# The shared expert's down product placed behind the routed loop, and a reordered entry into the second attention

**Profiler page.** The page is one execution under the profiler, slowest core; times in us unless marked ns, Lnnn a source line. Parts: engine busy times, 40 slices in busy tenths (PEclk is TensorE's granted clock), DMA queues, the critical chain, the costliest instruction groups (busy, mean ns, idle before and its releaser), DMA issues.

```text
span 156.5 us, 4264 instructions
## 1 busy us (share of the span) xinstructions
PE 141.8 (91%) x1549; PEld 98.7 (63%) x1549; DVE 116.6 (75%) x335; ACT 92.7 (59%) x211; POOL 80.6 (52%) x99
## 2 busy tenths in 40 slices
PE   7969899999999979899998997599999889989992
PEld 2255367787774436799998962256778567534792
DVE  0499987889686699597778648968999995629371
ACT  3177988986824642355655035776678596677520
POOL 7186976564567663636666704376876521300000
PEclk9999999999999999999999999959999999999999
DMA  3999999996611114451100040000000000000012
GB/s 125 301 414 408 312 261 247 246 232 145 162 31 35 39 53 94 89 117 34 45 25 14 5 123 17 0 0 4 0 6 0 4 0 0 4 0 0 0 50 84
DMA packets 20821, 14.59 MB, mean 93 GB/s; under 512 B 4645, under 2 KB 19495, under 8 KB 20546
## 3 DMA queue, kind: packets, MB, share of 16 engines
q1 hardware_dynamic: 19490, 12.73, 32.0%
q0 software_dynamic: 736, 1.07, 2.2%
q10 hardware_dynamic: 576, 0.53, 1.0%
HBM read 7.87 MB, written 6.91 MB: 94 GB/s over the span
## 4 chain that ended last, share of the span: by engine, by line
PE 45%; DVE 17%; issue 14%; ACT 12%; POOL 7%; DMA 3%; POOLq 1%; DVEq 0%; ACTq 0%
PE pair L1101 21%; PE bank L1101 17%; POOL routed_rows L451 5%; PE bank L1194 5%; ACT big L595 3%; ACT Pe L590 2%; DVE Sa L811 2%; POOL rstd L335 2%; DVE Sa L788 2%; DVE st L744 1%; ACT xn L492 1%; DMA big<-routed_rows 1%; DVE big L995 1%; DMA routed_rows<-big 1%; DVE mv L749 1%
## 5 line engine op out<-in xcount | busy, mean ns | idle before, releaser
L361 POOL TENSOR_TENSOR Sx<-Sa,mx 128x512 f32<-128x512 f32 x21 | 22.0, 1047 | 13.5 <-DVE mx L813 6.1
L335 POOL TENSOR_TENSOR rstd<-ve,nhalf 128x2 f32<-128x2 f32 x16 | 11.7, 730 | 24.9 <-DVE ve L752 24.7
L595 ACT ACTIVATE big<-bank 128x512 f32<-128x512 f32 x32 | 18.0, 596 | 5.3 <-PE bank L1194 5.3
L590 ACT ACTIVATE Pe<-Sx 128x512 f32<-128x512 f32 x32 | 19.7, 632 | 2.0 <-POOL Sx L361 1.6
L1194 PE MATMUL bank<-cst,Pe 128*128 128x128 f32 x128 | 18.9, 284 | 1.1 <-ACT Pe L590 0.9
L451 POOL DMA_INDIRECT routed_rows<-big x15 | 14.6, 973 | 9.7 <-issue 5.1
L1194 PEld LDWEIGHTS bank<-cst,Pe 128*128 128x128 f32 x128 | 14.2, 143 | 7.3 <-issue 4.0
L1101 PE MATMUL bank<-Vx,big 128*64 128x18 f32 x448 | 15.6, 212 | 2.0 <-ACT big L595 2.0
L1101 PEld LDWEIGHTS bank<-Vx,big 128*64 128x64 f32 x448 | 14.2, 138 | 4.9 <-ACT big L595 4.7
L492 ACT ACTIVATE xn<-xr,nmr,rstd 128x128 f32<-128x128 f32 x22 | 10.0, 488 | 5.6 <-DVE nmr L758 5.6
L1101 PE MATMUL pair<-Kx,QT 32*64 32x256 f32 x256 | 12.5, 418 | 0.6 <-DVE Sa L811 0.4
(11 more groups left out here) (175 smaller groups left out, 324.1 us busy)
## 6 DMA issues: line engine op xcount, KB each, us to landing
sorted_rows<-empty SPq DMA_DIRECT2D x1, 4752.0 KB, 28.5
wgu<-rgu SPq DMA_DIRECT2D x1, 2048.0 KB, 11.2
wdn<-rdn SPq DMA_DIRECT2D x1, 1024.0 KB, 13.7
big<-sorted_rows SPq DMA_DIRECT2D x15, 66.0 KB, 2.1
ctxT<-ctx_in SPq DMA_DIRECT2D x2, 256.0 KB, 4.4
xr<-x_in SPq DMA_DIRECT2D x2, 256.0 KB, 5.0
wf<-ffn SPq DMA_DIRECT2D x1, 512.0 KB, 5.2
out<-xr SPq DMA_DIRECT2D x4, 128.0 KB, 1.8
```

What stands on the lines that cost most here:

```text
L335: pool.tensor_tensor(rstd[:, w], ve[:, w], nhalf[:, w], ALU.pow).then_inc(s_pow, 1)
L361: pool.tensor_tensor(Sx[:, hh, :].rearrange("p (h k) -> p h k", h=HH), Sa[:, (2, n % 2)[hh], :].rearrange("p (h k) -> p h k", h=HH), last_ ...
L590: act.activation(Pe[:, u % 3, :], Sx[:, hh, :], ACT.Exp).then_inc(s_exp, 1)
L595: act.activation(PT[:, 4 * hh:4 * hh + 4, cols(n, P)], bank3(T_BANK[hh], 4), ACT.Copy).then_inc(s_pt, 1)
```

**Old kernel.**

- median of 3 runs: 158.69 us (157.8 to 158.94)
- the profiled execution: 158.31 us
- its span, first to last instruction: 156.5 us
- busy PE, DVE, ACT, POOL: 91%, 75%, 59%, 52% of the span
- chain that ended last: PE 45%, DVE 17%, issue 14%, ACT 12%, POOL 7%, DMA 3%
- mean granted TensorE clock: 0.989 of full

**Computes.**

```
x = x + tanh(g_xattn[0]) * xattn0(layernorm(x), ctx)
x = x + tanh(g_ffn[0])   * (shared_swiglu(layernorm(x)) + routed_swiglu(layernorm(x)))
x = x + tanh(g_xattn[1]) * xattn1(layernorm(x), ctx, attn_bias, key_padding_mask)
x = x + tanh(g_ffn[1])   * lora_relu_ffn(layernorm(x))

shared = (silu(x @ wg.T) * (x @ wu.T)) @ wd.T
```

**Patch.** On PE, `shared_down(0)` leaves its place ahead of the routed loop. Its first half (tiles 0 and 1) goes into the loop's last turn, ahead of the last `routed_down`, and its second half stands behind the loop, ahead of `shared_down(1)`. In its old place stand three matmuls on zeros ahead of the table read, and one behind it instead of three. `pour_bias` for the second score bank moves behind `v_proj`, where it replaces three matmuls on zeros. Two matmuls on zeros are added between `xn_transpose(2, 1)` and `q_proj(1, 1)`.

On DVE, `bias_mask` moves ahead of the loop, where `shared_out(0)` stood; `mask_keys` begins one tile earlier; `shared_out(0)`, `shared_out(1)` and `mix_weights` follow behind all `mask_keys`. At the second entry `mean_rstd(2, 2)` and `unit_e(1, 0)` move into the middle of the statistics of piece 3, ahead of its mean and variance.

On ACT, the last of the four `v_evac` moves behind `normalise(2, 0)`, and `normalise(2, 2)` moves behind `score_evac(1, 0)` and `xnT_evac(2, 1)`.

```diff
@@ scalar @@
-            for c in range(CH):
-                for e in range(2):
-                    v_evac(1, c, e)
+            for e in range(2):
+                v_evac(1, 0, e)
+            v_evac(1, 1, 0)
             normalise(2, 0)
+            v_evac(1, 1, 1)
             xnT_evac(2, 0)
             normalise(2, 1)
             q_evac(0)
-            normalise(2, 2)
             act.wait_ge(s_rh, SLOT_TILES)
             for n in range(POURED):
                 score_evac(1, n)
             xnT_evac(2, 1)
+            normalise(2, 2)
             attention(1)
@@ vector @@
                 for n in range(PAIRS):
-                    unit_e(layer, n)
+                    if (layer, n) != (1, 0):
+                        unit_e(layer, n)
...
-            shared_out(0)
+            bias_mask()
             for j in range(SLOT_TILES):
...
-                if j == 1:
-                    bias_mask()
                 if j == 2:
-                    mix_weights()
-                if j == 3:
                     dve.wait_ge(s_kt, 2 * CH)
-                if j >= 3:
-                    mask_keys((j - 3) // HG, (j - 3) % HG)
-            for k in range(SLOT_TILES - 3, HG * PIECES):
+                if j >= 2:
+                    mask_keys((j - 2) // HG, (j - 2) % HG)
+            for k in range(SLOT_TILES - 2, HG * PIECES):
                 mask_keys(k // HG, k % HG)
-            shared_out(1)
+            for c in range(CH):
+                shared_out(c)
+            mix_weights()
...
-            residual2(3)
-            mean_rstd(2, 2)
+            def first_unit():
+                mean_rstd(2, 2)
+                unit_e(1, 0)
+
+            residual2(3, first_unit)
             attention(1, relu_first)
@@ tensor @@
                             xn_transpose(2, 1)
+                            keep_warm(6, 2)
                         q_proj(layer, 1)
...
                     step(3)
-                    shared_down(0)
...
-            def shared_down(c):
+            def shared_down(c, of=range(TPC)):
                 pe.wait_ge(s_shh, (2, 4)[c])
-                for i in range(TPC):
+                for i in of:
...
-                ins.then_inc(s_sdn, 1)
+                if of[-1] == TPC - 1:
+                    ins.then_inc(s_sdn, 1)
 
             attention(0, shared_up)
+            pe.wait_ge(s_kt, 2 * CH)
+            keep_warm(5, 3)
             pe.wait_ge(s_te, 1)
             pe.wait_ge(d_rgu, 16)
             pe.wait_ge(d_rdn, 16)
-            pe.wait_ge(s_kt, 2 * CH)
             first_col = table(teo, (E - 1) * 2 * D, mybir.EngineType.PE)
-            keep_warm(2, 3)
+            keep_warm(2, 1)
...
+                if j == SLOT_TILES + 2:
+                    shared_down(0, range(2))
                 if j >= 3:
                     routed_down(j - 3)
 
+            shared_down(0, range(2, TPC))
             shared_down(1)
             pe.wait_ge(s_xsT, SLOT_TILES)
-            pe.wait_ge(s_rh, SLOT_TILES)
             for n in range(POURED):
-                for hh in range(2):
-                    pour_bias(n, hh)
+                pour_bias(n, 0)
...
             v_proj(1, 1)
-            keep_warm(5, 3)
+            pe.wait_ge(s_rh, SLOT_TILES)
+            for n in range(POURED):
+                pour_bias(n, 1)
```

**After the run.** Faster: a run takes 0.58% less time than it did.

The changed kernel takes 158.13 us in the median of 20 runs (156.71 to 163.79), against 158.42 (157.69 to 161.76) of 20 runs of the kernel before on the same chip. The ratio is 0.9942, with a 95% interval from 0.9914 to 0.997: faster, but by 0.6% or some 0.9 us, less than half of the forecast 2.33 us and inside the 1% around no change. The profiled execution took 157.05 us, its span 155.2.

The account below looks back on a forecast made before the run. The prediction took PE to bound the routed loop, at 1.45 us a turn. Loop 1.03 plus second entry 1.3 made a gain of 2.33 us: 158.69 - 2.33 = 156.36, rounded 156.4, range 155.2 to 158.4.

Parts of the forecast that it names:

- The loop: Routed loop: 0.7 us from an earlier head and 0.33 from a shorter turn, 1.03 in all (bounds 0.15 and 1.25).
- a sign of being wrong: On DVE ahead of the loop: `bias_mask` taking longer than 1.4 us would show the forecast wrong.
- Neither rival at the head of the loop: DVE held off by POOL's copies (158.4 us, chance 0.06); granted clock falling at the loop's head (158.0, chance 0.10).
- The entry: Second entry: the add of pair 1 and the query copy come earlier, gain 1.3 us (bounds 0.3 and 1.7).
- its factor is there at 102.0, and the add of pair 1 starts at 102.0: Second entry on DVE: after POOL's power for piece 3 at 101.8, the add starts at 102.0 instead of 102.71.
- the rule of the shared port pair: At `bias_mask`: a two-SBUF-input DVE instruction waits for POOL's; one copy's wait would take 0.27 us off the gain.
- the entry gives little: Rival at the second entry: the later power of piece 3 decides, gain 1.03 + 0.3, 157.4 us; chance 0.12.
- DVE held off by the copies: Rival ahead of the loop: `bias_mask` gets through only behind POOL's seventh copy, gain 0.28, 158.4 us; chance 0.06.
- a fall of the clock at the head of the loop: Rival: 3.3 us at half speed costs 1.65, 158.0 us, chance 0.10; a lasting fall, 159.7 and more, chance 0.08.
- The first maximum: Second entry on DVE: starts at about 99.2 instead of 99.48 in times of before, just behind the factor of piece 2.
- With PE warm the scores of pair 2 are done by 103.6: Second entry on PE: without the clock's fall these scores come well ahead of DVE, part of the 1.3 us gain.

Follow-up runs that it names:

- the loop's part alone: Changed kernel with the second entry's order as before and five matmuls on zeros in PE's wait there: 156.53 us, ratio 0.9876; 156.51 with the clock up.
- POOL held: Changed kernel with POOL's first subtraction of layer 1 (pair 0) waiting until DVE has made the factor of piece 3: 156.16 us, ratio 0.9884.
- the three series: Runs of the kernel before, unchanged, in the three series of the experiments: 157.75 us with the clock up (20 runs), 158.42 with it fallen (25).
- the second experiment: Changed kernel with DVE making the factor of piece 3 by two instructions that each read one SBUF tensor: 156.14 us, ratio 0.9861.
- the loop's part: Changed kernel with the second entry put back as before, without matmuls on zeros there: 157.01 us, ratio 0.9924.
- the entry's part: Kernel before with the second entry's changes alone; loop, side work and poured biases as before: 158.16 us, ratio 1.0006.

**Why the prediction was right and wrong.**

**The loop was right, place by place.** The first gate and up products start 0.66 us earlier (63.14 to 62.48), forecast 0.7; the second load came later than I had it, but the first transpose came sooner: the 0.3 that I had added for moving the table's values to registers does not show, as the zeros start at 61.07, right behind the read of 1.26 from 59.8. The turn of 1.78 is 1.45. `bias_mask` takes 0.49 and 0.98 and ends at 63.77, forecast 63.75, and the first multiply is 0.29 behind it, forecast 0.3. At 1.51 it is longer than the 1.4 that I had named as a sign of being wrong, and that cost nothing. `residual2(0)` starts 1.04 earlier, forecast 1.03, behind its load, with `weff` done 0.80 before. With the clock up the loop's part alone is worth 1.24 us in the medians. Neither rival at the head of the loop came about: the add was slowed by 0.29 us in all (0.69 to 0.98), not held through seven copies, and the granted clock stayed at 1.00 from 59.80 to 62.35 though PE was busy for 1.54 of those 2.55 us.

**The entry was wrong, by one sentence:** "its factor is there at 102.0, and the add of pair 1 starts at 102.0". In the new trace's times that is 100.97. The power came 0.2 late, and the factor was done at 102.01, because I counted it at its usual 0.16 us. In both orders the factor stands behind the maximum that releases POOL's subtraction; what the new order moved is piece 3's mean and variance, and with them POOL's power. In the entry of before the power was done at 100.28, so the factor followed the maximum at once and came first, at 101.60 against 101.76. Now the power ends at 100.99, when the maximum is there already: POOL goes from the power straight to the subtraction, and the factor, which waits for the power, comes second. My working had the power done at 101.8 and the maximum at 101.7, side by side, and did not ask what POOL does next. I weighed the rule of the shared port pair at `bias_mask`, where the add was long and the copies many, and not at an instruction of 0.16 us, where it decided. I also wrote that no row shows such a DVE instruction against a POOL one that began first; the rows at 17.65 and 17.49 of before do. The price, 0.83 us, was not in the sum, nor was it what my rival "the entry gives little" named: that rival had POOL's power as the late link. Its time, 157.4, was nearer than the forecast, for another reason. That the measured 158.13 lies inside the range of 155.2 to 158.4 is luck too: its upper end stood there for DVE held off by the copies and for a fall of the clock at the head of the loop, and neither came.

**The first maximum came no sooner.** At 98.44 it is 1.04 earlier than in the earlier trace rows, which is the loop's gain and no more: it waits 0.17 for the first scores, which PE ends at 98.42. In the order of before they had ended at 98.65 + 0.69 = 99.34, so there was at most 0.14 to win, and I had given it 0.28. Piece 3's mean and variance stand behind this maximum, and that is the 0.2 by which the power came late. Together: the query copy was forecast for 105.12 and came at 106.20; with POOL held it comes at 105.36. So 0.84 of the missing 1.08 is the held factor, and 0.24 the first maximum.

**The clock was the second error.** I took the fall of the earlier trace rows as part of the kernel before, and let its end count as gain ("With PE warm the scores of pair 2 are done by 103.6"). A mean clock that fits such a fall stands in 25 of the 49 counted runs of the three series, at a cost of 158.42 - 157.75 = 0.67 us; the 20 with the clock up had nothing to win. And the change brought its own: the clock falls in 6 of 15 runs, most likely behind the new wait of 1.40, and costs 158.23 - 156.98 = 1.25, which lifts the mean of the counted runs, 157.46, above the profiled run, 157.05. Of the forecast 1.3 us for the entry, the order by itself is worth 0.4, the clock up to 0.67 in about half of the runs, and the held factor takes 0.83 and lengthens the wait, 0.57 to 1.40, that the new fall most likely stands behind.

What stays open: why the clock falls in some runs of a kernel and not in others, behind the same wait. No run here tells that, nor where it fell in the one run of six with POOL held.

**What to carry to other kernels.**

When a reorder puts a DVE instruction beside a POOL one, look at which of them starts first and whether DVE reads two tensors from SBUF, for the smallest instruction too: its price is the rest of POOL's instruction. The maximum in a line's durations shows before the change is made that such a case exists, where the mean and the median hide it. Move such a factor to a form with one tensor, or let POOL wait for it, and look up the granted clock in several runs before the end of a fall is counted as gain.

**What was not expected of the hardware.**

An instruction of 0.16 us took 0.99 and 1.00 when POOL's subtraction of 1.05 and 1.15 had begun 0.07 and 0.16 us earlier, and 0.15 or 0.16 when it began first. In layer 0 of before, `xn` by a TENSOR_SCALAR with one 128x128 tensor took 1.14 us, against 0.34 a moment earlier, beside POOL's next multiply (18.60). So one tensor does not always keep an instruction clear of POOL; the 128x1 form of the factor, in the second experiment, was clear. The Trainium skill ("SBUF — State Buffer", section "SBUF: two separate sides") counts DVE's two-port modes among those that need the pair, which would fit the 128x128 row; no run here tests it.

The add of 128x512 beside POOL's copies was slowed from 0.69 to 0.98 us and not held for all seven, and POOL paid in turn. Its copies in after, then the second group in before:

```profile
61.31 1.92 POOL L447 COPY Pe<-wgu 128x512 f32 x3 [3.27 <-issue]
63.17 1.63 POOL L447 COPY oT<-wgu 128x512 f32 x2
...
63.03 1.16 POOL L447 COPY oT<-wgu 128x512 f32 x2
```

Three copies took 1.92 in place of 1.72 and two 1.63 in place of 1.16, 0.67 more in all, about what the add takes by itself. Both would fit a pair that changes hands between POOL's instructions; no run here tests it.

A wait of PE of 1.40 or 1.57 us is followed by the lower clock in some executions of one kernel and not in others: 25 of 49 before, 6 of 15 after, and with five matmuls on zeros in the wait none of eight (after) and one of ten (before). The place of the fall is seen only in the profiled executions of before, of the loop's part and of the entry's part; for the others the mean clock is all there is.
